# Attention scores in two pairs of PSUM banks instead of five single banks

### Which function is being tuned?

```python
q = jnp.concatenate([q_nope, q_pe], axis=-1)        # 128 + 64 per head, q_pe after rope
k = jnp.concatenate([k_nope, k_rope], axis=-1)
scores = jnp.einsum('bqhd,bkhd->bhqk', q, k) * scale
scores = jnp.where(causal[None, None], scores, -jnp.inf)
probs = jax.nn.softmax(scores.astype(jnp.float32), axis=-1)
out = jnp.einsum('bhqk,bkhv->bqhv', probs, v)
```

### What was edited?

A step's two halves go into two neighbouring banks, a pair. Two pairs go round among the score steps and the transposes. The maximum of a step is one operation over 1024 elements, read from the pair, and so are the copy into the ring and the row reduction of a job. TensorE signals once for a step and waits for a whole pair. The rope rounds and the sums share the fifth bank, and a job's sums move one slot on where a rope round has the same slot.

```diff
-            BANKS, MB, O_BANK = 5, 5, 7
+            PAIRS_OF_BANKS, SPARE, MB, O_BANK = 2, 4, 5, 7
...
+            def sum_slots():
+
+                slots = [WEIGH[LAST[k]] + SUM_LAG for k in range(len(JOBS) - 1)]
+                for k, s in enumerate(slots):
+                    if projected_in[s] and s + 1 not in slots:
+                        slots[k] = s + 1
+                return slots + [WEIGH[LAST[-1]]]
...
-            unit_order = []
+            pair_order, spare_order = [], []
             for n in range(SLOTS):
-                unit_order += [("score", n, o) for o in range(2) if n < STEPS]
-                unit_order += [("turn", k, o) for k in turned_in(n) for o in range(2)]
-                unit_order += [("project", r) for r in projected_in[n]]
-                unit_order += [("sum", k) for k in summed_in(n)]
-            unit_at = {u: i for i, u in enumerate(unit_order)}
-
-            def bank_of(*unit):
-                return unit_at[unit] % BANKS
+                pair_order += [("score", n)] if n < STEPS else []
+                pair_order += [("turn", k) for k in turned_in(n)]
+                spare_order += [("project", r) for r in projected_in[n]]
+                spare_order += [("sum", k) for k in summed_in(n)]
+            pair_at = {u: i for i, u in enumerate(pair_order)}
+            spare_at = {u: i for i, u in enumerate(spare_order)}
+
+            def banks_of(*unit):
+                at = 2 * (pair_at[unit] % PAIRS_OF_BANKS)
+                return ps[:, at:at + 2, :]
...
-                    def bank(*unit):
-
-                        i = unit_at[unit]
-                        if i >= BANKS:
-                            kind, k, *o = unit_order[i - BANKS]
+                    def banks(*unit):
+
+                        i = pair_at[unit]
+                        if i >= PAIRS_OF_BANKS:
+                            kind, k = pair_order[i - PAIRS_OF_BANKS]
                             if kind == "score":
-                                e.wait_ge(copied, 2 * k + o[0] + 1)
-                            elif kind == "turn":
-                                if o[0]:
-                                    e.wait_ge(max_reduced, 2 * k + 2)
-                                else:
-                                    e.wait_ge(max_split, 2 * k + 2)
-                            elif kind == "project":
+                                e.wait_ge(copied, k + 1)
+                            else:
+                                e.wait_ge(max_split, 2 * k + 2)
+                        return banks_of(*unit)
+
+                    def spare(*unit):
+
+                        i = spare_at[unit]
+                        if i:
+                            kind, k = spare_order[i - 1]
+                            if kind == "project":
                                 e.wait_ge(abs_copied, 2 * k + 2)
                             else:
                                 e.wait_ge(sums_copied, k + 1)
-                        return ps[:, i % BANKS, :]
+                        return ps[:, SPARE, :]
...
-                            last.then_inc(scored, 1)
+                        last.then_inc(scored, 1)
...
-                            e.wait_ge(scored, 2 * n + o + 1)
-                            v.tensor_tensor(top[:, o, :], ps[:, bank_of("score", n, o), :], before, ALU.max).then_inc(maxed, 1)
...
+                        e.wait_ge(scored, n + 1)
+                        v.tensor_tensor(top[:, :, :], banks_of("score", n), before, ALU.max).then_inc(maxed, 1)
...
+                        v.reduce_max(maxima, both.rearrange("p o (i j) -> p (o i) j", i=GH), AX.X).then_inc(max_reduced, 1)
...
-                        for o in range(2):
-                            if j == 0:
-                                e.wait_ge(scored, 2 * n + o + 1)
-                            else:
-                                e.wait_ge(maxed, max_count(n, o))
-                            e.activation(ring[:, PLACE[n], o, :], ps[:, bank_of("score", n, o), :], ACT.Copy).then_inc(copied, 1)
+                        if j == 0:
+                            e.wait_ge(scored, n + 1)
+                        else:
+                            e.wait_ge(maxed, max_count(n))
+                        e.activation(ring[:, PLACE[n], :, :], banks_of("score", n), ACT.Copy).then_inc(copied, 1)
```

More of the change, by code:

```diff
@@ L1292, in build @@
             SUM_LAG = 2
+            def sum_slots():
[4 more added lines that the diff above has]
+                return slots + [WEIGH[LAST[-1]]]
+            SUM_AT = sum_slots()
             def summed_in(n):
-                return [k for k in ended_in(n, SUM_LAG) if k + 1 < len(JOBS)] + [k for k in ended_in(n, 0) if k + 1 == len(JOBS)]
+                return [k for k in range(len(JOBS)) if SUM_AT[k] == n]
             TAIL = len(JOBS) - 2
@@ L1312, in begins_job, with max_count @@
                 return any(STEP[m][1] == 0 for m in weighed_in[n + 1])
-            unit_order = []
+            pair_order, spare_order = [], []
             for n in range(SLOTS):
-                unit_order += [("score", n, o) for o in range(2) if n < STEPS]
-                unit_order += [("turn", k, o) for k in turned_in(n) for o in range(2)]
-                unit_order += [("project", r) for r in projected_in[n]]
-                unit_order += [("sum", k) for k in summed_in(n)]
-            unit_at = {u: i for i, u in enumerate(unit_order)}
-            def bank_of(*unit):
-                return unit_at[unit] % BANKS
+                pair_order += [("score", n)] if n < STEPS else []
[7 more added lines that the diff above has]
+                return ps[:, at:at + 2, :]
             later_keys = [sum(1 for _, j in STEP[:n + 1] if j) for n in range(STEPS)]
             SUMMED_BY_PE = [keys == 1 or k >= TAIL for k, keys in enumerate(KEYS)]
-            def max_count(n, o):
-                return 2 * (later_keys[n] - 1) + o + 1
+            def max_count(n):
+                return later_keys[n]
             def outputs_of(e, c):
@@ L1438, in project @@
                         e.wait_ge(set_landed[s % 2], 32 * (s // 2 + 1))
-                        b = bank("project", r)
+                        b = spare("project", r)
                         for m in range(2):
@@ L1450, in scores @@
                         diagonal = j == KEYS[k] - 1
+                        both = banks("score", n)
                         for o in range(2):
-                            b = bank("score", n, o)
+                            b = both[:, o, :]
                             tile = JOBS[k][0] % 2
@@ L1458, in scores @@
                                                  maskb[:, :].unsqueeze(1).to_broadcast([P, GH, P]), start=False, stop=True)
-                            last.then_inc(scored, 1)
+                        last.then_inc(scored, 1)
                     def turn(k):
-                        for o in range(2):
-                            if KEYS[k] == 1:
-                                e.wait_ge(copied, 2 * LAST[k] + o + 1)
-                                src = ring[:, PLACE[LAST[k]], o, :]
-                            else:
-                                e.wait_ge(maxed, max_count(LAST[k], o))
-                                src = top[:, o, :]
-                            b = bank("turn", k, o)
+                        if KEYS[k] == 1:
+                            e.wait_ge(copied, LAST[k] + 1)
+                        else:
+                            e.wait_ge(maxed, max_count(LAST[k]))
+                        src = ring[:, PLACE[LAST[k]], :, :] if KEYS[k] == 1 else top
+                        both = banks("turn", k)
+                        for o in range(2):
                             for i in range(GH):
-                                last = t_.transpose(b[:, P * i:P * i + P], src[:, P * i:P * i + P], ident[:, :])
-                            last.then_inc(turned, 1)
+                                last = t_.transpose(both[:, o, P * i:P * i + P], src[:, o, P * i:P * i + P], ident[:, :])
+                        last.then_inc(turned, 1)
                     def spread(k):
@@ L1501, in sum_columns @@
                             e.wait_ge(probs_summed, later_keys[LAST[k]])
-                        b = bank("sum", k)
+                        b = spare("sum", k)
                         for m in steps:
@@ L1524, in _ @@
                             sum_columns(k)
-                    e.wait_ge(copied, 2 * STEPS)
+                    e.wait_ge(copied, STEPS)
                     e.wait_ge(abs_copied, 2 * ROUNDS)
@@ L1541, in shift @@
                             e.wait_ge(max_spread, k + 1)
-                        e.wait_ge(copied, 2 * m + 2)
+                        e.wait_ge(copied, m + 1)
                         piece = ring[:, PLACE[m], :, :]
@@ L1549, in running_max @@
                             return
-                        for o in range(2):
[L1551 to L1558, removed]
```

(29 more changed lines are left out.)

### Where does the old version spend its time?

The page is one execution under the profiler, slowest core; times in us unless marked ns, Lnnn a source line. Parts: engine busy times, 40 slices in busy tenths (PEclk is TensorE's granted clock), DMA queues, the critical chain, the costliest instruction groups (busy, mean ns, idle before and its releaser), DMA issues.

```text
span 1071.0 us, 16612 instructions
## 1 busy us (share of the span) xinstructions
PE 1015.8 (95%) x5550; PEld 662.0 (62%) x5550; DVE 855.2 (80%) x1337; ACT 765.9 (72%) x1227; POOL 789.1 (74%) x451
## 2 busy tenths in 40 slices
PE   5969999999999999999999999999999898799998
PEld 5957655565555655555455555555555445778887
DVE  5768998898899898989899989898889893454343
ACT  3567888787887897887788888888888665352342
POOL 2242597989799989979999999999999766340400
PEclk9899999999999999999999999999999899899999
DMA  9552102211212121212011111121412015620000
GB/s 273 188 200 60 45 21 61 60 50 35 62 50 66 49 57 36 75 46 63 20 59 35 60 31 55 49 59 38 143 50 57 21 30 179 211 79 21 20 18 23
DMA packets 81748, 73.77 MB, mean 69 GB/s; under 512 B 21472, under 2 KB 70112, under 8 KB 81408
## 3 DMA queue, kind: packets, MB, share of 16 engines
q1 hardware_dynamic: 78720, 65.11, 19.9%
q0 software_dynamic: 1824, 5.78, 1.5%
q10 hardware_dynamic: 1120, 1.84, 0.5%
HBM read 40.58 MB, written 15.07 MB: 52 GB/s over the span
## 4 chain that ended last, share of the span: by engine, by line
PE 67%; POOL 9%; issue 6%; DVE 5%; ACT 3%; DMA 3%; SPq 0%; POOLq 0%; DVEq 0%; ACTq 0%
PE ps L1455 28%; PE ps L1492 18%; POOL acc L1686 6%; PE ps L413 5%; PE ps L1442 3%; PE ps L356 3%; PE ps L433 3%; PE ps L1482 2%; PE ps L1471 2%; DMA wt_lo_first<-ffn_scratch 1%; DVE ring L1544 1%; PE ps L1508 1%; PE ps L1457 1%; DVE top L1560 1%; DVE act_lo L321 1%
## 5 line engine op out<-in xcount | busy, mean ns | idle before, releaser
L1686 POOL TENSOR_TENSOR acc<-acc,ring 128x1024 f32<-128x1024 f32 x203 | 487.4, 2401 | 28.7 <-ACT ring L1631 10.3
L1631 ACT ACTIVATE ring<-ring 128x1024 f32<-128x1024 f32 x272 | 288.0, 1062 | 81.5 <-DVE ring L1544 80.2
L1544 DVE TENSOR_TENSOR ring<-ring,ps 128x1024 f32<-128x1024 f32 x272 | 325.1, 1206 | 4.8 <-PE ps L1482 1.2
L1626 ACT ACTIVATE ring<-ps 128x512 f32<-128x512 f32 x544 | 296.0, 596 | 29.9 <-DVE top L1560 16.6
L1560 DVE TENSOR_TENSOR top<-ps,top 128x512 f32<-128x512 f32 x420 | 278.9, 685 | 38.6 <-PE ps L1455 26.6
L1492 PE MATMUL ps<-ring,KN 128*64 128x512 f32 x1088 | 267.6, 611 | 3.1 <-ACT Osb L1637 3.1
L1455 PE MATMUL ps<-QH,k_hi 128*128 128x512 f32 x544 | 239.3, 440 | 8.7 <-ACT ring L1626 7.5
L1455 PE MATMUL ps<-QL,k_hi 128*128 128x512 f32 x544 | 214.3, 394 | 0.0
L1455 PE MATMUL ps<-QH,k_lo 128*128 128x512 f32 x544 | 213.0, 392 | 0.0
L1455 PEld LDWEIGHTS ps<-QH,k_hi 128*128 128x128 f32 x544 | 102.5, 188 | 130.9 <-issue 79.9
L1492 PEld LDWEIGHTS ps<-ring,KN 128*64 128x64 f32 x1088 | 65.6, 137 | 114.8 <-issue 96.6
(11 more groups left out here) (195 smaller groups left out, 1276.9 us busy)
## 6 DMA issues: line engine op xcount, KB each, us to landing
XW<-XS SPq DMA_DIRECT2D x128, 64.0 KB, 1.9
Qf<-RS SPq DMA_DIRECT2D x128, 64.0 KB, 2.0
o_scratch<-Osb SPq DMA_DIRECT2D x32, 256.0 KB, 2.2
RB<-r_scratch SPq DMA_DIRECT2D x62, 128.0 KB, 2.9
outputs_first<-o_scratch SPq DMA_DIRECT2D x12, 512.0 KB, 7.5
RT<-in_rope_q_dram SPq DMA_DIRECT2D x15, 256.0 KB, 3.2
QS<-qt_scratch SPq DMA_DIRECT2D x14, 256.0 KB, 3.1
X<-in_L_attn_x_dram SPq DMA_DIRECT2D x4, 512.0 KB, 9.2
```

The source lines that it names most:

```text
L1544: v.tensor_tensor(piece, piece, ps[:, MB:MB + 2, :], ALU.subtract).then_inc(shifted, 1)
L1626: e.activation(ring[:, PLACE[n], o, :], ps[:, bank_of("score", n, o), :], ACT.Copy).then_inc(copied, 1)
L1631: e.activation(piece, piece, ACT.Exp, scale=SCALE).then_inc(probs_ready, 1)
L1686: e.tensor_tensor(a, before, ring[:, PLACE[m], :, :], ALU.add).then_inc(probs_summed, 1)
```

### How fast was the old version?

| | before |
|---|---|
| median of 3 runs | 1073.81 us (1073.09 to 1074.95) |
| profiled execution, its own time | 1072.77 us |
| profiled execution, span | 1071.0 us |
| TensorE matmul busy | 1015.8 us (95%) |
| VectorE busy | 855.2 us (80%) |
| GpSimd busy | 789.1 us (74%) |
| ScalarE busy | 765.9 us (72%) |

### What happened to the run time?

The kernel now needs 4.7% more time.

The changed kernel takes 1123.51 us (median of 4 runs, 1121.15 to 1124.73) against 1073.45 us for the kernel before (4 runs, 1070.80 to 1074.95): 1.0466 times as long, 95% interval 1.0438 to 1.0495. It is 50.1 us slower.

A forecast was written before the change was run, and what follows sets the result against it. TensorE was taken to bound the attention part. A credit of 5 us for VectorE savings, plus 15 us for scores behind transposes and 15 us for other steps' waits, gave +25 us: 1098 us, between 1074 and 1122.

The forecast's parts named there:

- TensorE as the bound: Attention part: TensorE sets the end, full from 560 to 660 us; shortening only VectorE or ScalarE work gains little.
- 24 us of savings on VectorE: Merged operations: 15 us from maxima over 210 steps, 9 us from row reductions over 32 jobs, nothing from copies.
- The credit: Of the 24 us saved on VectorE, mostly off the path, 5 us were taken off the time.
- The score behind the transposes: Job ends: this score waits for the copy of the step just ahead, about 0.9 us in half of 32 jobs, 15 us.
- The step that failed: Job ends: transposes take a whole pair, so the score behind them needs the copy of the step just ahead; 15 us.
- The other steps: Remaining steps: waits for copies, 44.8 us in all, grow by about a third, 15 us, through whole-step maximum and copy.
- The other way out: Rope rounds and sums leave the bank rotation, halving 44.8 us of waits: time near 1050 us; faster had chance 0.17.

The follow-up runs named there:

- the pair's waits alone: Kernel before, banks and half operations kept, with waits added so TensorE gets a bank only when it would get the pair: 1088.68 us, ratio 1.015.
- the later start alone: Kernel before, five single banks and half operations kept, each half handled only when the whole step is ready: 1090.65 us, ratio 1.0164.
- both sets of waits: Kernel before with waits for banks as if in pairs and for the whole step before each half operation, nothing merged: 1121.30 us, ratio 1.046.

### Why was the prediction wrong in size?

The prediction said slower, 1098 us with 1074 to 1122; 1123.51 us came out, a loss of 50.1 us instead of 25.

**The main cause.** TensorE sets the end of the attention part, and the change makes it wait for PSUM banks, through two things that act together. With two pairs in rotation instead of five single banks, the transposes at a job's end and the scores behind them need banks whose copy to SBUF has only just become possible; and the maximum and the copy of both halves in one operation each start only when the second half is in, so these copies end later. With the first alone, put into the kernel before as waits, the time rose by 15.6 us, with the second alone by 17.6, with both by 48.2, close to the 50.1 of the change. With both, but the first only at the ends of jobs, it rose by 38.1. Splitting the maximum again in the changed kernel gave 21.6 us back.

**TensorE as the bound** was right. The same 4240 matmuls of the attention part took 875 us instead of 823, although VectorE's busy time in that stretch fell by 33.6 us. The prediction put 24 us of savings on VectorE, from 210 steps (240 have a maximum), and credited 5 of them to the time. The durations were right (1.22 us for a maximum where two halves took 1.28, 1.23 for a reduction where two took 1.50). The credit was not measured by itself. With all the waits and none of the merged operations the kernel was 48.2 us slower than before, with the change itself 50.1, but only the change has the stops at the fifth bank (below), which may hide a saving: between one score step and the next, the kernel with the waits alone lost 13.3 us and the changed kernel 8.4. The Trainium skill (Perfetto Trace Analysis, section Optimizing Scalar/DVE Operations) says that grouping into larger operations can improve throughput where the engine is saturated, and that where the engine is not saturated but leaves other engines idle, breaking instructions up may let the work finish sooner. The trace agrees with the second half: VectorE went from 92% to 84% busy between 560 and 660 us while TensorE began to stand idle, and the split maximum was faster.

**The score behind the transposes** was priced at 15 us, from a delay of 0.9 us in about half of 32 jobs. Measured, the transposes with a score right behind them became 12.8 us longer. The wait was right, and so was the delay in seven places (0.9 us on average); the sum was close by luck, as there were only nine such places instead of 16, and the two others lost about 3 us each.

**The step that failed** is the end of the job: "The transposes now take a whole pair, so the score behind them needs the copy of the step just ahead." The sentence has the rotation right and follows it one unit too late. The transposes themselves stand two units behind the job's last step, so they need that step's copy, and this wait got no price. It is the largest item: the score steps with transposes behind them, where the wait for the transposes shows, became 22.6 us longer, and the idle time of the transposes for a copy rose from 1.9 to 19.5 us (in the kernel before it was 4.2 with the pair's waits alone, 8.3 with the later start alone and 20.0 with both). At the end of one job with 11 steps, the transposes of the kernel before began 0.21 us before that copy ended, so its trace would have put 0.2 us on the wait. In the changed kernel TensorE stood still there for 1.23 us. The other microsecond is the later end of the copy: counted from the first score of the step it came after 4.61 us instead of 3.57, since 1.24 us of maximum and then 1.03 us of copy for both halves now lie in a row between the last score and the transposes, where before the first half's maximum was already done and only 0.69 us of the second half's and 0.60 us of its copy were left. With the maximum alone in halves the same stop measured 0.63 us.

The Trainium skill (PSUM — Partial Sum Buffer, section PSUM bank collisions raise a hardware error) says that two engines may not access the same bank on the same partitions at once, two reads included. In line with it, in both kernels the copy of a step waits by semaphore for the maximum of the same scores, and in the job just told of it began 0.10 us behind that maximum (570.24 against 570.14 us); no run here lets the two overlap.

**The other steps** were priced at 15 us, by waits for copies that grow by a third, and came to 15.9 (8.4 for score steps in front of score steps, 5.4 for two sums that waited for a rope round's copy out of the shared fifth bank, 2.2 for all else). The size was right, the reason given was only half of it: the fifth bank's part was not in it. Of the 48.2 us that the waits cost, leaving the pair's waits out of all score steps but the ones at job ends saved 10.1.

**The other way out**, that rope rounds and sums no longer turn the rotation and the waits shrink toward 1050 us, did not happen: the score matmuls' and their loads' waits for copies grew from 44.8 to 73.2 us, and the fifth bank added a wait of its own.

In sum, the terms that had a price gave 12.8 + 15.9, some 29 us against the forecast 25 (a credit, if there was one, is already taken off in these), and the one without a price gave 22.6.

Open stays how much the shared fifth bank costs for itself. The trace puts 5.4 us on it; it was not run alone. The change and the kernel before with the same waits differ by 1.9 us, within the runs' spread, but they differ in the merged operations too, so that a cost of the fifth bank and a saving of the merged operations may have cancelled.

### What carries over to other kernels?

Merging two half operations that already run back to back can save little (here 0.06 us in 1.28 for a maximum, 0.27 in 1.50 for a reduction), and takes away the head start of the first half; where the operation stands between a matmul and the release of its bank, ask how much later the bank comes free, not how busy the engine is. When a rotation of buffers is regrouped, write down for every user, the rare ones too (here the transposes at a job's end), which release it now waits for, and look in the trace how long before its start that release came: here it came 0.2 us after the start, so the wait was certain. And price two such changes together, since a wait that is just hidden becomes visible when its release also moves (here 15.6 and 17.6 us alone, 48.2 together).

### What did the runs show of the hardware?

In the changed kernel TensorE's granted clock fell to half (1.2 of 2.4 GHz) in stretches of the attention part where the kernel before had full clock. The fences show one of them: the timeline (sums, then scores) and the windows of busy time, whose third number from the right is the clock.

```profile
299.70 1.08 PE L1524 MATMUL ps<-acc,ones 128*32 128x256 f32 x8 [2.57 <-ACT Qf L589]
...
301.31 0.63 PE L1472 MATMUL ps<-QL,k_hi 128*128 128x512 f32 x1
...
301.74 0.63 PE L1472 MATMUL ps<-QH,k_lo 128*128 128x512 f32 x1
```
```profile
299.20:306.00 6.80, 6.30 (x20) 2.83 (x22) 3.68 (x4) 2.63 (x4) 5.05 (x3) 0.50 0.15 40
306.00:312.00 6.00, 6.00 (x32) 2.81 (x29) 2.46 (x3) 4.42 (x6) 5.86 (x4) 1.00 0.05 13
```

TensorE had stood still for 2.57 us, waiting for a rope round's copy out of the fifth bank, and then its matmuls started 0.43 us apart instead of 0.23 until 306 us. The other sum that waited 2.57 us for the fifth bank ended its wait at 187.2 us, and the clock was at half from 186.6 to 193.4 us. Whether these stops brought the clock down was not tested; if they did, a stop cost more than its own length. It is a small part of the loss: the mean clock over the span was 0.977, and the kernel before with both sets of waits and no merged operation reached 0.984, before's 0.985 nearly, and was as slow within 2.2 us.
